# Moving VectorE's x3 of the last batch ahead of batch 6's means, variances and epsilon

## What was changed

VectorE issues the four instructions of `x3(LAST)` between the two statistics passes of batch 6 and their aggregation and epsilon, where before they followed these. Nothing is added or taken away, and all waits stay as they are.

```diff
             y_stats(LAST - 1)
+            x3(LAST)
             y_mean_var(LAST - 1)
             y_var_eps(LAST - 1)
-            x3(LAST)
             centre(LAST - 1, 0)
             bottleneck_bias(LAST)
```

## What the kernel has to compute

```python
x = x + (x @ W0[cat] + b0[cat])                        # layer 0
p = softmax(mask(tanh(x @ W1 + b1) @ v))               # layer 1
x = x + (p @ x) / cnt
x = x + (x @ W2[tok].T + b2[tok])                      # layer 2
z = relu(x @ Wd + bd); y = x + z @ Wu + bu             # layer 3
x = x + (y - mean(y)) * rsqrt(var(y) + 1e-5) * g + b
```

## Baseline

| what | value |
|---|---|
| time, median of 3 runs | 83.82 us (83.31 to 83.93) |
| time of the profiled execution | 83.42 us |
| its span | 81.7 us |
| busy: PE, DVE, ACT, POOL | 88%, 69%, 55%, 54% of the span |
| GpSimd's output sum of batch 5 | 73.50 to 74.92 us |
| store issues of batches 5, 6, 7 (first half), 7 (second half) | 74.94, 75.95, 78.57, 79.48 us |
| stores of out_tm, median from issue to landing | 2.0 us |

### One profiled run, no edit

The page is one execution under the profiler, slowest core; times in us unless marked ns, Lnnn a source line. Parts: engine busy times, 40 slices in busy tenths (PEclk is TensorE's granted clock), DMA queues, the critical chain, the costliest instruction groups (busy, mean ns, idle before and its releaser), DMA issues.

```text
span 81.7 us, 1623 instructions
## 1 busy us (share of the span) xinstructions
PE 71.5 (88%) x384; PEld 57.5 (70%) x384; DVE 56.2 (69%) x266; ACT 44.6 (55%) x136; POOL 43.8 (54%) x98
## 2 busy tenths in 40 slices
PE   4969999997999999999999999997999986958600
PEld 4958878674858896889688869884788775845400
DVE  0100535959486879787978797789996999398880
ACT  0000055445835782879197909786996797766000
POOL 6520409544100278497859646966995549096220
PEclk9999999999999999999999999999999999999985
DMA  0798989997997999973000300030030000300612
GB/s 0 219 278 233 237 329 403 394 393 215 288 306 253 343 382 394 403 266 150 0 0 8 128 0 0 0 128 4 0 128 0 0 0 8 128 0 0 257 37 92
DMA packets 7098, 13.08 MB, mean 160 GB/s; under 512 B 802, under 2 KB 1314, under 8 KB 7090
## 3 DMA queue, kind: packets, MB, share of 16 engines
q1 hardware_dynamic: 5776, 10.47, 36.4%
q10 hardware_dynamic: 1314, 2.52, 9.6%
HBM read 10.88 MB, written 2.11 MB: 159 GB/s over the span
## 4 chain that ended last, share of the span: by engine, by line
PE 61%; DVE 17%; ACT 9%; DMA 4%; issue 3%; SPq 2%; DVEq 0%
PE ps_v L323 17%; PE ps_l L312 13%; PE ps_sd L374 6%; PE ps_p L364 6%; PE ps_y L410 5%; DMA w_sb<-w_dram 4%; PE ps_y L387 3%; DVE x_fm L531 2%; PE ps_y L312 2%; ACT prob L702 2%; DVE stats L542 2%; SPq L252 2%; PE ps_t L350 2%; PE ps_t L353 2%; PE ps_sd L334 2%
## 5 line engine op out<-in xcount | busy, mean ns | idle before, releaser
L323 PE MATMUL ps_v<-wt_sb,x_fm 128*128 128x320 f32 x64 | 19.5, 435 | 0.3 <-ACT v_tm L691 0.3
L323 PEld LDWEIGHTS ps_v<-wt_sb,x_fm 128*128 128x128 f32 x64 | 11.2, 190 | 3.7 <-POOL wt_sb L856 0.5
L884 POOL TENSOR_TENSOR scaled<-n_tm,gc_sb 128x256 f32<-128x256 f32 x12 | 8.5, 726 | 8.1 <-ACT n_tm L732 8.1
L871 POOL TENSOR_TENSOR x3c<-x_tm,gc_sb 128x256 f32<-128x256 f32 x12 | 8.4, 724 | 7.2 <-ACT x_tm L727 7.2
L312 PE MATMUL ps_l<-x_fm,w_sb 128*128 128x256 f32 x48 | 11.4, 381 | 0.0
L374 PE MATMUL ps_sd<-x_fm,wt_sb 128*128 128x257 f32 x32 | 9.1, 406 | 1.8 <-DVE x_fm L531 1.8
L531 DVE SCALAR_TENSOR_TENSOR x_fm<-ps_t,ps_p,own 128x128 f32<-128x128 f32 x32 | 9.1, 349 | 1.4 <-ACT own L718 1.4
L312 PEld LDWEIGHTS ps_l<-x_fm,w_sb 128*128 128x128 f32 x48 | 9.0, 190 | 1.3
L856 POOL TENSOR_TENSOR wt_sb<-wt_sb,ident 128x256 f32<-128x256 f32 x8 | 5.8, 726 | 7.2 <-DMA wt_sb<-w_dram 7.2
L364 PE MATMUL ps_p<-prob_t,v_tm 128*128 128x129 f32 x64 | 8.9, 283 | 0.0
L374 PEld LDWEIGHTS ps_sd<-x_fm,wt_sb 128*128 128x128 f32 x32 | 4.8, 188 | 5.2 <-issue 4.0
(11 more groups left out here) (92 smaller groups left out, 136.7 us busy)
## 6 DMA issues: line engine op xcount, KB each, us to landing
wt_sb<-w_dram SPq DMA_DIRECT2D x8, 258.5 KB, 6.6
w_sb<-w_dram SPq DMA_DIRECT2D x8, 257.0 KB, 5.4
wt_sb<-w_dram SPq DMA_DIRECT2D x5, 321.0 KB, 5.0
gc_sb<-table_dram SPq DMA_DIRECT2D x6, 256.0 KB, 7.4
out_dram<-out_tm SPq DMA_DIRECT2D x6, 256.0 KB, 2.0
x_fm<-xT_dram ACTq DMA_DIRECT2D x4, 256.0 KB, 5.3
wt_sb<-w_dram ACTq DMA_DIRECT2D x3, 321.0 KB, 5.9
x_fm<-xT_dram SPq DMA_DIRECT2D x3, 256.0 KB, 5.4
```

The source lines that it names most:

```text
L323: mm = nc.tensor.matmul(ps_v[:, s * 512:s * 512 + V_COLS], x1_fm[b][:, k, s * P:(s + 1) * P], wt_sb[b][:, k * V_COLS:(k + 1) * V_COLS], st ...
L871: nc.gpsimd.tensor_tensor(x3c[b][:, s, :], x3_tm[b][:, s, :], gc_sb[b][:, DIM:2 * DIM], ALU.add).then_inc(x3c_ready, 1)
L884: nc.gpsimd.tensor_tensor(scaled[b][:, s, :], n_tm[b][:, s, :], gc_sb[b][:, 0:DIM], ALU.mult).then_inc(scaled_ready, 1)
```

## On the chip

The kernel needs nearly the same time, 0.45% less.

The changed kernel takes 83.41 us, median of 21 runs (83.02 to 83.81), against 83.82 us before (83.31 to 84.09, 21 runs). The ratio is 0.9955, with a 95% interval of 0.9939 to 0.9970. That is 83.82 x 0.0045 = 0.38 us less (0.25 to 0.51), a real gain, and under 1%.

A forecast was written before the change was run, and what follows sets the result against it. The prediction took one serial chain of the last batch, through x3 to the last store, to bound the kernel. Taking 0.41 us off it gave 83.82 - 0.41 = 83.41 us, predicted as 83.4 us, range 83.0 to 83.9.

The forecast's parts named there:

- a serial chain to the end: Last batch: batch 6's statistics, aggregation and epsilon, x3 of batch 7, projection down at 73.42, bias at 74.59, to the last store.
- The forecast of 0.41 us: At the projection down: x3 starts near 72.26 instead of 72.67, limited by ScalarE's own, a gain of 0.41 us.
- the chain moves as a whole: Behind the projection down to the end: everything comes 0.41 us earlier, 83.82 - 0.41 = 83.41 us.
- the displaced work still fits: Behind x3: VectorE free near 74.1, bias due at 74.18; GpSimd's rstd ends at 74.55, batch 6's output due at 74.65.
- Epsilon's 0.40 us: Batch 6's epsilon on VectorE: its 0.40 us may shrink as GpSimd stands idle then, but off the chain.
- The way to a slower kernel: Last stores: batch 5's, 1 us later, and batch 6's crowd batch 7's; with late rstd 0.8 us, 84.2 us; slower chance 0.04.

## Looking back

### Why the prediction was right

**The main cause.** The kernel went from 83.82 to 83.41 us because x3 of the last batch, the head of a serial chain to the end, no longer waits for batch 6's epsilon on VectorE. Measured from the start of ScalarE's `own`, x3 begins at 0.51 us instead of 0.90, and VectorE's last output at 6.82 us instead of 7.20. The same 0.38 us stands in the timed ratio of 0.9955 (0.25 to 0.51 us). With epsilon alone moved behind x3 the kernel took 83.44 us against 83.80 (ratio 0.9954, 0.9933 to 0.9976), and x3 started at 0.51 us again: that one operation is the whole gain.

**Why 0.38 and not 0.61 us.** The two aggregations and the epsilon of batch 6 held VectorE from 72.06 to 72.67 in the kernel before. The prediction said that only 0.41 of this could be won, since x3 also needs `own`. The changed kernel shows VectorE idle for 0.25 us with `own` as releaser. With x3 put even ahead of the statistics it still started 0.51 us behind the start of `own`, after 2.35 us of idle time, and the kernel took 83.98 us against 83.80, which is no gain (ratio 1.0026, 0.9998 to 1.0055). The forecast of 0.41 us was 0.03 too high.

**That the chain moves as a whole.** The prediction took every hundredth of x3's start as one of the end. With x3 put one centring later than before (0.39 us in the trace) the last output came 0.39 us later, and the kernel took 84.12 us against 83.80 (0.31 us more, 0.09 to 0.52).

**That the displaced work still fits.** The prediction had VectorE free just ahead of the bias, and GpSimd's rstd ending 0.10 us ahead of the output that needs it. In the changed kernel the centring ended at 74.60, the projection down at about 74.62 and the bias began at 74.65; rstd ended at 74.29 + 0.70 = 74.99, and the output began at 75.11. Both fit, with 0.02 and 0.12 us to spare. With epsilon alone behind x3, where VectorE idled 0.34 us ahead of the bias, the bias began at the same 74.65, so the displaced work did not hold it up. It was close: where 0.75 us of statistics had to run behind x3 as well, the bias came 0.66 us later and the gain was lost.

**Epsilon's 0.40 us.** The prediction only remarked that it might shrink, GpSimd being idle then, and that this would be off the chain. Yet its own sum counted on the shrinking without saying so. It gave the aggregations and epsilon 0.44 us behind x3 (73.31 to 73.75), where they had held VectorE 0.61 us. With 0.61 and 0.4 us for the centring, VectorE would have been free at about 74.32, 0.14 us after the bias was due at 74.18. Epsilon did shrink to 0.17 us, and the three instructions held VectorE 74.12 - 73.77 = 0.35 us, so the step came out. Before the change, though, epsilon stood on the chain, and its wait for GpSimd was the larger part of what was to be won. With GpSimd's rstd ahead of its scaling and nothing else changed, epsilon took 0.17 us, x3 began 0.25 us sooner behind `own`, and the kernel took 83.45 us against 83.80 (ratio 0.9965, 0.9939 to 0.9990). So of 0.38 us about 0.25 was a wait beside GpSimd, and the rest, about 0.13, VectorE's own work in front of a chain. This split rests on the traces, since the intervals of the timed gains overlap.

**The way to a slower kernel.** It was to be the stores: batch 5's, delayed, and batch 6's would crowd those of batch 7. GpSimd's output sum of batch 5 did move about 1 us later (3.27 us behind batch 6's statistics instead of 2.23). Its store was issued at 76.39 instead of 74.94, and that of batch 6, behind it in SyncE's program, at 76.77 instead of 75.95; the latter took 2.3 us instead of 2.0. So it landed near 79.1, after the first store of batch 7 was issued at 78.62. The two stores of batch 7, which the prediction put at some 2 us each, landed in 1.7 us as before, so nothing of it reached the end.

### What to carry to other kernels

In a drained pipeline, look at what the last batch's first serial step waits for on its own engine, and move ahead of it only as far as its other input allows: the second releaser caps the gain, here at 0.39 us of 0.61. What is moved behind must fit in the next wait of that engine, so move the least that reaches the cap (epsilon alone did, and kept 0.34 us in reserve). Before pricing an instruction by its duration, compare it with its siblings on the same line: epsilon's 0.40 us was 0.17 of work and 0.23 of waiting for another engine, and reordering that other engine won 0.25 of the 0.38 us too. Compare the traces from a common anchor near the change, since two executions of the same instructions stood 0.4 us apart before they reached it.

### What the runs showed of the hardware

A VectorE operation on 128x2 elements that takes 0.17 us elsewhere took 0.40 us beside GpSimd's 128x256 multiplication. In the kernel before it ended at 72.75, and GpSimd's two multiplications at 71.31 + 1.41 = 72.72:

```profile
71.31 1.41 POOL L884 TENSOR_TENSOR scaled<-n_tm,gc_sb 128x256 f32<-128x256 f32 x2 [1.88 <-ACT n_tm L732]
```

With x3 one operation later it was the same: epsilon from 72.99 to 73.39, GpSimd until 71.96 + 1.41 = 73.37. Both times it ended right behind GpSimd's instruction, so it reads as a wait for that end and not as slower work. The trace shows it as a long instruction, not as idle time with a releaser, so it is found by the spread of one line's durations. In the kernel before:

```profile
L551 DVE TENSOR_SCALAR veps<-meanvar x7: 169/170/403, 30.6 to 72.3; 128x2 f32<-128x2 f32 x7
```

In the changed kernel, and with GpSimd's rstd first, the same line reads at most 171 ns. The two aggregations beside the same multiplication took 0.25 us together, and 0.24 where GpSimd was idle, so not every VectorE instruction is caught.

An early batch shows a second case, in lines that no experiment changed: `nmean`, also 128x2 elements, beside a product of GpSimd. In the kernel before:

```profile
31.78 0.72 POOL L856 TENSOR_TENSOR wt_sb<-wt_sb,ident 128x256 f32<-128x256 f32 x1
32.24 0.28 DVE L580 SCALAR_TENSOR_TENSOR nmean<-meanvar,rstd 128x2 f32<-128x2 f32 x1
```

And in the changed kernel:

```profile
32.16 0.73 POOL L856 TENSOR_TENSOR wt_sb<-wt_sb,ident 128x256 f32<-128x256 f32 x1
32.44 0.46 DVE L580 SCALAR_TENSOR_TENSOR nmean<-meanvar,rstd 128x2 f32<-128x2 f32 x1
```

Elsewhere the line takes 0.15 to 0.18 us. It ended at 32.52 and 32.90, GpSimd's product at 32.50 and 32.89. VectorE's next instruction starts at 32.45 and 32.82, 0.37 us apart, where the instructions just ahead were 0.20 us apart. So at this wait, 0.18 us longer in the one execution, the distance between the two traces grows from 0.20 to 0.37 us; it is 0.42 where they reach the change. Why GpSimd's product started 0.38 us later is open.

The Trainium skill says this in "SBUF — State Buffer", section "Who interferes with whom": VectorE and GpSimd share a pair of SBUF ports under an exclusive lock, a `tensor_scalar` can take it when it runs in a two-port mode, and the one that issues later is blocked wholly. The traces agree, with epsilon's 0.40 us against 0.17 and the ends 0.02 to 0.03 us apart; in which mode it ran, and the lock itself, they do not show. They show that two elements per partition are enough to be caught, and that reordering GpSimd alone takes the wait away.
